# Transformer layer on eight cores: two token tiles in turn on the first value-weight quarters, matmuls on zeros at the start, another order between attention and inner layer, and spills ahead of weight loads

## The diff under test

Tile 1 of the tokens takes each of the first value-weight quarters in turn with tile 0: `x` of tile 1 is loaded behind the first quarter, and TensorE's program runs tile 0's and tile 1's passes mixed. TensorE runs matmuls on zeros (`first_warm`, 26, 4 and 8 of them) ahead of and between the first passes. The identity matrix comes with `x` of tile 0 in one load and GpSimd copies it out; GpSimd also sets the ones in `v_st` and the zeros. GpSimd makes three low weight parts after tile 1 is normalised, where one of them came after it before. VectorE's order at the start is written out anew. Between attention and inner layer, one half of tile 0's residual goes behind the statistics of tile 1, tile 1's residual goes ahead of tile 0's second root, the low parts of the normalised tiles go behind all normalising, and the 14 and 6 matmuls ahead of the two transposes become 18 and 2. `spill` is issued ahead of `load_wqk`. The core of the diff:

```diff
@@ -50,7 +50,8 @@
 EARLY = 2
 RAW, GU_RING, WD_RING, H_RING = 6, 4, 8, 8
 LAG, LATE = 2, 8
-KEEP_WARM = (14, 6)
+FIRST_WARM = (26, 4, 8)
+KEEP_WARM = (18, 2)
 EPS = 1e-5
 SCALE = HD ** -0.5
 EXACT = 1 << 12
...
@@ -159,7 +160,8 @@
         o_hi_at = cursor[0]
         o_hi = sb("o_hi", [P, KC, QW], F32R)
         o_lo = sb("o_lo", [P, KC, QW], F32R)
-        x_in = [sb(f"x_in{t}", [P, DIM], F32, at=probs_at + 4 * KB * t) for t in range(TT)]
+        x0_ident = sb("x0_ident", [P, DIM + P], F32, at=probs_at)
+        x_in = [x0_ident[:, 0:DIM]] + [sb(f"x_in{t}", [P, DIM], F32, at=probs_at + 512 + 4 * KB * t)[:] for t in range(1, TT)]
         wv2_raw = sb("wv2_raw", [P, KC, N], F32, at=o_hi_at)
 
 
...
@@ -202,8 +204,8 @@
         gu_bank = bank[3:7]
         y_banks = [bank[5:7], [bank[7], bank[0]]]
 
-        c_in, ident_loaded, rows_in, rows_k = sem("c_in"), sem("ident_loaded"), sem("rows_in"), sem("rows_k")
-        const_ready, ones_ready, chain = sem("const_ready"), sem("ones_ready"), sem("chain")
+        c_in, ident_ready, rows_in, rows_k = sem("c_in"), sem("ident_ready"), sem("rows_in"), sem("rows_k")
+        const_ready, ones_ready, chain, zeros_ready = sem("const_ready"), sem("ones_ready"), sem("chain"), sem("zeros_ready")
         var_ready, rstd_ready = sem("var_ready"), sem("rstd_ready")
         x0_loaded = [sem(f"x0_loaded{n}") for n in range(OH)]
         x_loaded = [sem(f"x_loaded{t}") for t in range(1, TT)]
...
@@ -311,13 +313,12 @@
                                      qk_dram[s][b][:, part, :].rearrange("(h d) t -> d h t", d=HD)).then_inc(stacked[s][b], 16)
 
             for n in range(OH):
-                sp.dma_start(x_in[0][:, n * N:(n + 1) * N], x[0:P, n * N:(n + 1) * N]).then_inc(x0_loaded[n], 16)
-            sp.dma_start(ident[:], ident_in).then_inc(ident_loaded, 16)
-            load_wv(0, KC // 2 - 1)
+                sp.dma_start(x0_ident[:, n * N:n * N + (N, N + P)[n]], x0[:, n * N:n * N + (N, N + P)[n]]).then_inc(x0_loaded[n], 16)
+            load_wv(0, 1)
             for t in range(1, TT):
-                sp.dma_start(x_in[t][:], x[t * P:(t + 1) * P, :]).then_inc(x_loaded[t - 1], 16)
+                sp.dma_start(x_in[t], x[t * P:(t + 1) * P, :]).then_inc(x_loaded[t - 1], 16)
                 if t == 1:
-                    load_wv(KC // 2 - 1, KC // 2)
+                    load_wv(1, KC // 2)
             for n in range(RING):
                 load_wqk(n)
             sp.dma_start(bias_qk[:], b_qk).then_inc(c_in, 16)
...
@@ -334,8 +335,8 @@
                 sp.dma_start(k_stack[b][3 * HD:3 * HD + 2, :, :].rearrange("p h t -> p (h t)").bitcast(F32),
                              k_rows_dram).then_inc(rows_k, 16)
             for item in range(PRE):
+                spill(item)
                 load_wqk(item + RING)
-                spill(item)
                 gather(item)
 
             for m in range(HEADS):
...
@@ -418,15 +419,17 @@
 
         @block.tensor
         def _(pe):
-            pe.wait_ge(ident_loaded, 16)
-
             def values(half, t, first, last, dst):
 
                 order = [(pair, c) for pair in range(PASSES) for c in range(KC)]
+                if half == 0 and t < 2:
+
+                    order = [(pair, 2 * k + e) for k in range(KC // 2) for pair in range(2) for e in range(2)]
+                    order += [(2, 2 * k + e) for k in range(KC // 2) for e in range(2)]
                 if half == 0 and t == 0:
 
-                    order = [(pair, 2 * k + e) for k in range(KC // 2) for pair in range(2) for e in range(2)]
-                    order += [(2, 2 * k + e) for k in (0, 1, 3, 2) for e in range(2)]
+                    lows = order[4 * KC // 2:]
+                    order = order[0:12] + lows[0:2] + order[12:16] + lows[2:]
                 for r in range(first, last):
                     pair, c = order[r]
                     if half == 0 and pair < 2 and c % 4 == 0:
...
@@ -476,13 +479,29 @@
                         tr.then_inc(x_tr, 1)
 
 
+            def first_warm(count):
+                for _ in range(count):
+                    nc.tensor.matmul(proj_bank[0][:, 0:QW], q_stack[1][:, 0, 0:P], q_stack[1][:, 0, :], start=True, stop=True)
+
+            pe.wait_ge(zeros_ready, 1)
+            first_warm(FIRST_WARM[0])
+            pe.wait_ge(ident_ready, 1)
             transpose_x(0)
-            for t in range(TT - 1):
-                wait(pe, v_lo_ready, t - 1)
-                cut = VP // 2 if t else VP - KC // 2
-                values(0, t, 0, cut, v1_banks[t % 2])
-                transpose_x(t + 1)
-                values(0, t, cut, VP, v1_banks[t % 2])
+            first_warm(FIRST_WARM[1])
+            values(0, 0, 0, 4, v1_banks[0])
+            first_warm(FIRST_WARM[2])
+            values(0, 0, 4, 8, v1_banks[0])
+            transpose_x(1)
+            values(0, 0, 8, 18, v1_banks[0])
+            values(0, 1, 0, 4 * KC // 2, v1_banks[1])
+            values(0, 0, 18, VP, v1_banks[0])
+            values(0, 1, 4 * KC // 2, VP - KC // 2, v1_banks[1])
+            transpose_x(2)
+            values(0, 1, VP - KC // 2, VP, v1_banks[1])
+            pe.wait_ge(v_lo_ready, 1)
+            values(0, 2, 0, VP // 2, v1_banks[0])
+            transpose_x(3)
+            values(0, 2, VP // 2, VP, v1_banks[0])
             pe.wait_ge(xt_hi_ready, 2 * TT)
             pe.wait_ge(xt_lo_ready, 2 * TT)
             queries_keys(0, 0, QK)
...
@@ -730,11 +749,15 @@
                 nc.scalar.activation(qk_f[s][:], proj_bank[s][:, 0:w], ACT.Identity, bias=bias_qk[:, col:col + 1],
                                      scale=-SCALE if s == 0 else 1.0).then_inc(qk_out, 1)
 
-            for k in range(KC // 2):
-                if k < 2:
-                    x_high(0, k)
+            for k in range(2):
+                x_high(0, k)
                 split_wv(k)
-            for t in range(1, TT):
+            split_wv(2)
+            x_high(1, 0)
+            split_wv(3)
+            x_high(1, 1)
+            values_high(0, 0)
+            for t in range(2, TT):
                 for k in range(2):
                     x_high(t, k)
                 values_high(0, t - 1)
...
@@ -943,26 +966,34 @@
                 nc.vector.tensor_scalar(x_mean[:, t:t + 1], mean_var[:, norm % STATS, 0:1], 1.0, None, ALU.mult).then_inc(x_mean_ready, 1)
 
             nc.vector.memset(neg_half[:], -0.5).then_inc(const_ready, 1)
-            norm = statistics(halves_of(x_in[0]), [(loaded, 16) for loaded in x0_loaded])
+            def input_stats(t):
+                return statistics(halves_of(x_in[t]), [(loaded, 16) for loaded in x0_loaded] if t == 0 else [(x_loaded[t - 1], 16), ()])
+
+            def low_half_x(t, k):
+                low_half(x_banks[t % 2], xt_hi, xt_lo, t, k, xt_hi_ready, xt_lo_ready)
+
+            norm = input_stats(0)
             normalize(x_in[0], x_in[0], norm, xn_ready)
             keep_mean(norm, 0)
-            nc.vector.memset(v_st[0][:, :, :, 2, :].bitcast(F32), 1.0).then_inc(ones_ready, 1)
-            for t in range(TT):
-
-                if t + 1 < TT and t > 0:
-                    norm = statistics(halves_of(x_in[t + 1]), [(x_loaded[t], 16), ()])
-                low_rows(x_banks[t % 2], xt_hi, xt_lo, t, xt_hi_ready, xt_lo_ready)
-                if t == 0:
-                    norm = statistics(halves_of(x_in[t + 1]), [(x_loaded[t], 16), ()])
-                if t + 1 < TT:
-                    normalize(x_in[t + 1], x_in[t + 1], norm, xn_ready)
-                if t + 1 == TT - 1:
-                    keep_mean(norm, 1)
-                if t == 0:
-                    low_wv(0, KC // 2 - 1)
-                    nc.vector.memset(v_st[1][:, :, :, 2, :].bitcast(F32), 1.0).then_inc(ones_ready, 1)
-                if t >= 1:
-                    values_low(0, t - 1)
+            low_half_x(0, 0)
+            norm = input_stats(1)
+            low_half_x(0, 1)
+            normalize(x_in[1], x_in[1], norm, xn_ready)
+            for k in range(2):
+                low_half_x(1, k)
+            low_wv(0, KC // 2 - 1)
+            norm = input_stats(2)
+            normalize(x_in[2], x_in[2], norm, xn_ready)
+            values_low(0, 0)
+            norm = input_stats(3)
+            for k in range(2):
+                low_half_x(2, k)
+            normalize(x_in[3], x_in[3], norm, xn_ready)
+            keep_mean(norm, 1)
+            values_low(0, 1)
+            for k in range(2):
+                low_half_x(3, k)
+            values_low(0, TT - 2)
             dve.wait_ge(c_in, 16 * 5)
             nc.vector.tensor_scalar(bias_qk[:, 0:GROUPS], bias_qk[:, 0:GROUPS], -SCALE, None, ALU.mult).then_inc(const_ready, 1)
             values_low(0, TT - 1)
...
@@ -1074,12 +1105,11 @@
                 link(nc.vector.bn_aggr(mean_var[:, n, :], bn[:, n].rearrange("p a s -> p (a s)")))
                 nc.vector.tensor_scalar(var_eps[:, n:n + 1], mean_var[:, n, 1:2], EPS, None, ALU.add).then_inc(var_ready, 1)
 
-            def residual(t):
```

(62 more changed lines are left out.)

## What the kernel has to compute

```python
def attn(x, w_qkv, b_qkv, w_out, b_out):              # x 4 x 512 x 1024
    q, k, v = split(x @ w_qkv.T + b_qkv)              # 32 heads of 32
    scores = q @ k.T / sqrt(32) + slopes * positions  # causal mask
    return softmax(scores) @ v @ w_out.T + b_out
def ffn(x, ...):                                      # int32 weights, 2752 wide
    return ((silu(x @ w_gate.T * s_gate) * (x @ w_up.T * s_up)) @ w_down.T) * s_down
x = x + layernorm(attn(layernorm(x)))
x = x + layernorm(ffn(layernorm(x)))
```

## Where the time went without the edit

| | before |
|---|---|
| median of 3 runs (lowest to highest) | 360.13 us (359.92 to 360.81) |
| time of the profiled execution | 359.31 us |
| its span, slowest core | 357.5 us (cores 356.3 to 357.5) |
| granted TensorE clock, by core | 0.989 to 0.997 |
| TensorE busy | 331.9 us, 93% |
| VectorE, ScalarE, GpSimd busy | 247.5, 212.2, 133.1 us |
| chain that ended last | PE 75%, DVE 9%, DMA 4%, ACT 4%, issue 3%, POOL 3% |

### Profiler output for the unedited kernel

The page is one execution under the profiler, slowest core; times in us unless marked ns, Lnnn a source line. Parts: engine busy times, 40 slices in busy tenths (PEclk is TensorE's granted clock), DMA queues, the critical chain, the costliest instruction groups (busy, mean ns, idle before and its releaser), DMA issues.

```text
span 357.5 us, 6092 instructions; the slowest of 8 cores (356.3 to 357.5 us)
## 1 busy us (share of the span) xinstructions
PE 331.9 (93%) x2116; PEld 294.6 (82%) x2116; DVE 247.5 (69%) x457; ACT 212.2 (59%) x369; POOL 133.1 (37%) x117
## 2 busy tenths in 40 slices
PE   1799999999999999999979997899999999999991
PEld 1578888888898888898868876799999999999980
DVE  4496144546566656868787868899977686778655
ACT  1532153556465657677889866748867566576322
POOL 0659369735366552759868402300000000000002
PEclk9999999999999999999999999999999999999997
DMA  6993386577354353768789143999999998830003
GB/s 190 317 309 134 121 214 158 159 250 206 94 151 144 137 160 105 203 226 202 242 220 334 59 169 112 295 317 344 335 346 341 361 323 279 297 124 2 0 3 122
DMA packets 25276, 72.43 MB, mean 203 GB/s; under 512 B 3429, under 2 KB 8693, under 8 KB 22550
## 3 DMA queue, kind: packets, MB, share of 16 engines
q1 hardware_dynamic: 25242, 71.99, 63.7%
HBM read 64.64 MB, written 7.42 MB: 202 GB/s over the span
## 4 chain that ended last, share of the span: by engine, by line
PE 75%; DVE 9%; DMA 4%; ACT 4%; issue 3%; POOL 3%; SPq 0%; DVEq 0%; ACTq 0%; POOLq 0%
PE bank L635 23%; PE bank L464 15%; PE bank L672 10%; PE bank L440 9%; PE bank L588 6%; PE bank L569 5%; PE bank L511 4%; PE bank L561 3%; POOL wv_lo L1236 2%; DMA k_stack<-qk_dram 2%; DVE probs L1028 2%; ACT pt_hi L777 1%; DMA qk_dram<-qk_parts 1%; DVE o_lo L1016 1%; DVE bn L896 1%
## 5 line engine op out<-in xcount | busy, mean ns | idle before, releaser
L1216 POOL TENSOR_TENSOR rstd<-var_eps,neg_half 128x1 f32<-128x1 f32 x10 | 5.5, 550 | 148.2 <-DVE var_eps L899 131.9
L1053 DVE TENSOR_TENSOR pt_lo<-bank,pt_hi 128x256 fp32r<-128x256 f32 x64 | 35.5, 558 | 25.2 <-ACT pt_hi L777 23.9
L983 DVE TENSOR_REDUCE w_max<-gu_raw 128x1 f32<-128x1024 int32 (+1 forms) x44 | 52.2, 1190 | 0.0
L635 PE MATMUL bank<-yt_hi,gu_hi 128*128 128x256 f32 x344 | 48.2, 283 | 0.3 <-ACT yt_hi L806 0.3
L635 PE MATMUL bank<-yt_lo,gu_hi 128*128 128x256 f32 x344 | 48.3, 283 | 0.0
L635 PEld LDWEIGHTS bank<-yt_hi,gu_hi 128*128 128x128 f32 x344 | 45.5, 191 | 2.1 <-issue 0.5
L794 ACT ACTIVATE gu_hi<-gu_raw 128x1024 fp32r<-128x1024 int32 (+1 forms) x44 | 45.0, 1030 | 1.9 <-DMA gu_raw<-in_w_gu 1.2
L1028 DVE CUSTOM_DVE_ANT_0 probs<-bank,mask 128x256 f32<-128x256 f32 x64 | 33.0, 553 | 18.7 <-PE bank L561 18.6
L635 PEld LDWEIGHTS bank<-yt_lo,gu_hi 128*128 128x128 f32 x344 | 44.3, 192 | 0.0
L770 ACT ACTIVATE probs<-probs,neg_max 128x256 f32<-128x256 f32 x64 | 37.4, 610 | 8.7 <-DVE neg_max L1028 7.4
L1243 POOL TENSOR_TENSOR w_lo<-w_raw,w_hi 128x1024 fp32r<-128x1024 f32 x16 | 38.5, 2409 | 1.3
(11 more groups left out here) (108 smaller groups left out, 685.4 us busy)
## 6 DMA issues: line engine op xcount, KB each, us to landing
gu_raw<-in_w_gu SPq DMA_DIRECT2D x21, 1024.0 KB, 11.3
wd_raw<-in_w_down SPq DMA_DIRECT2D x22, 512.0 KB, 12.6
w_raw<-in_w_qk SPq DMA_DIRECT2D x16, 512.0 KB, 4.9
k_stack<-qk_dram SPq DMA_DIRECT2D x24, 256.0 KB, 5.7
wv_raw<-in_w_v SPq DMA_DIRECT2D x8, 512.0 KB, 12.4
qk_dram<-qk_parts SPq DMA_DIRECT2D x16, 256.0 KB, 2.4
wo_raw<-in_w_out SPq DMA_DIRECT2D x8, 512.0 KB, 5.7
q_stack<-qk_dram SPq DMA_DIRECT2D x24, 128.0 KB
```

What stands on the lines that cost most here:

```text
L635: mm = nc.tensor.matmul(dst, ws[:, w if whole else 0, c, :], ys[:, c, :], start=(k == 0 and c == 0 and (whole or w == 0)), stop=(k == (2 i ...
L983: nc.vector.tensor_reduce(w_max[:, 3 * j + w:3 * j + w + 1], src, AX.XY if w < 2 else AX.X, ALU.max, apply_absolute_value=True).then_inc(s ...
L1053: nc.vector.tensor_tensor(pt_lo[n % 2][at], tr_bank[i][:, 0:WIDTH[i]].rearrange("p (j q) -> p j q", q=P), pt_hi[n % 2][at].bitcast(F32), A ...
```

## Measured

The edit hardly moved the run time (-0.44%).

| | before | after |
|---|---|---|
| median of 5 runs each | 360.5 us | 358.67 us |
| ratio after to before, 95% interval | | 0.9956 (0.9941 to 0.9971) |
| profiled execution, its slowest span | 359.31, 357.5 us | 358.98, 357.2 us |
| spans of the eight cores | 356.3 to 357.5 us | 352.7 to 357.2 us |
| mean of the eight spans | 356.9 us | 354.4 us |

The account below looks back on a forecast made before the run. The prediction took TensorE to carry most of the chain, unfed at the start and at the handover to the inner layer. Gains of 1.7 + 0.2 + 1.6 = 3.5 us turn 360.13 into 356.6 us, range 354.6 to 358.9.

Parts of the forecast that it names:

- The start begins the projections 1.7 us earlier: Kernel start: query and key projections begin near 32.7 us instead of 34.41, 1.7 us gained.
- the sum: Start: from 16.5 us, value matmuls 13.2 and transposes 1.8 us, ending near 31.5; 1.2 us of waiting gives 32.7.
- GpSimd's third low weight part: Start: three low parts after tile 1's normalising, 2.7 to 3.3 us each; the third near 23 us costs about 1.2.
- The matmuls on zeros: Start: zeros ahead of the early slow value matmuls (0.40 us each) remove about 1.7 us if nothing else waits.
- An earlier start shifts everything behind it: Between start and handover: TensorE carries most of the chain, so an earlier start moves all that follows.
- The spills ahead of the weight loads bring 0.2 us: Before the first scores: spills ahead of weights shorten transfers, but TensorE's filler is about as long; 0.2 us gained.
- The handover brings 1.6 us: Attention to inner layer: a residual half (0.7 us) and low parts move back; inner layer at 226.2, not 227.82.
- The time moves as one core's chain does: Whole kernel: gains along TensorE's chain sum to 3.5 us and carry to the time, 360.13 to 356.6 us.
- The rival that the forecast named: Start: GpSimd's low parts 3 us later eat the gain, weight loads delayed; near 361.5 us; slower by over 0.3%: 0.04.

## Looking back

### Why the forecast missed

The main cause: of the 2.2 us that TensorE's projections begin earlier, 1.2 us are lost ahead of the first attention scores, where TensorE waits for the keys' way through device memory (stored, then gathered in another layout), and the slowest core loses more. That way got slower by the change itself: on the mean of the cores the key store is issued 1.5 us earlier than before, and yet the keys land 0.5 us later. GpSimd splits three weight items (10.5 us) before it splits the first queries, and begins them 2 us later than before; so the query store, the weight load now behind it and the query gather are issued in the 3.4 us right ahead of the key store, and from the first key store's issue to the key gather it is 6.5 us (core 0, and the mean) or 7.1 us (core 6) where it was 4.45 on core 0 and 4.0 on the mean. With the queries split ahead of the third weight item, and nothing else changed, the kernel took 355.38 us, 1.2% under the kernel before in place of 0.4%, and no core waited over 0.27 us.

Step by step:

- **The start begins the projections 1.7 us earlier.** 2.2 us on the mean, so the sum was near, but in part by luck. It took the last weight quarter as usable at 16.5 us and 58 value matmuls and 16 transposes behind it without a wait; core 0 ran 60 and 16 from 16.17 to 31.95 us. It charged 1.2 us for GpSimd's third low weight part, expected near 23 us; that part ended at 21.8 us (three in 8.1 us), and the ten low passes that could have waited for it took 2.5 us where ten without a wait take 2.3. The matmuls on zeros were said to remove 1.7 us (a figure beside the sum, not in it); without them the projections began 0.75 us later. The first passes that they speed up end at data that is not there yet: on five of the eight cores TensorE now waits 0.6 to 1.2 us for the second weight quarter's high part. And that nothing waits for the fourth token tile was assumed without a reason: it holds because GpSimd now waits until that tile is normalised. Without GpSimd's wait VectorE takes 3.33 us for two halves in place of 0.99, and the projections begin at 33.67 us, only 0.4 us ahead of before. The kernel before had the same 3.37 us.
- **An earlier start shifts everything behind it.** This is the step that failed. Ahead of the first scores the kernel before had little room: on the slowest core TensorE's filler ended 0.28 us before the keys came, and on the mean of the cores the keys lay ready for 1.6 us. The filler, the other projections that TensorE runs between the first key projection and the first scores, has a fixed length, 13.9 us (42.6 to 56.5 us before, 40.3 to 54.2 us after, on core 0), so there it now ends 2.3 us earlier. The key store goes out earlier too, but behind a pile of other transfers, and the keys land 0.5 us later: the room is used up and TensorE waits 1.1 us on the mean. The forecast had itself said that the filler there is about as long as the transfers, but used it only to size the gain from the spills, not to ask what an earlier start would meet.
- **The spills ahead of the weight loads bring 0.2 us.** With the old order put back in the new kernel the time was 359.73 us, so they bring about 1.4 us there; what the old order does is to put a 512 KB load right ahead of the key store. But for the first load the new order costs time: it waits for GpSimd's split and then goes out 2 us ahead of the key store. With that one load ahead of its spill again and the others behind, the kernel took 356.55 us.
- **The handover brings 1.6 us.** From VectorE's first statistics of the second tile (217.38 before, 218.80 on the slowest core after) to the first inner matmul it was 10.44 and is 8.82 us: 1.6 us. With the old order between attention and inner layer put back, the kernel took 360.34 us, 0.5% more. This term held in mechanism and size: the second tile's statistics take 0.65 us less from their start to their end, where 0.7 was forecast for the residual half that went behind them.
- **The time moves as one core's chain does.** The forecast summed on one core, but the time is that of the slowest of eight. The waits ahead of the first scores were 0 to 2.24 us, and on the core with the longest wait the granted clock then fell to 0.57 for 4 us, which cost 1.5 us more by the handover. Before, without waits, the cores lay within 1.2 us of each other; after, 4.5.

The rival that the forecast named, low value-weight parts too late on GpSimd, did not come, as the ten low passes show. GpSimd was late one stage further on.

One page bears on the pile of transfers. The Trainium skill, in "DMA: Bandwidth & Descriptors", section "Queues, rings and completion order", states that each DMA engine consumes the descriptors of a ring in ring order. The trace agrees: on the new kernel's core 6 the fourth weight load, the two key stores and the fifth load, issued in this order (40.55, 42.78, 43.48, 43.86), land in this order (46.9, 49.9, 50.6, 51.7). From the key store's first issue to the gather it was 7.1 us with the query store, a weight load and the query gather in the 3.4 us ahead of it, and 4.0 us with nothing in the 2.2 us ahead (the queries split first). But the order on the queue is not all: with the query gather and a weight load in the 1.8 us ahead it was 6.4 us (the old order of loads put back), and with the same two in the 2.3 us ahead 4.45 us (the kernel before). No run tells these two apart.

What stays open, then, is how much of the wait on a core is due to its own queue and how much to the seven others, which move the same data at the same time; it was not tried, and waits of one kernel differ by 2 us between cores with the same program.

### What to carry to other kernels

Where a stage ends with two things of nearly the same length, a filler on one engine and a chain of transfers, an earlier start of the filler is worth only the room between the two until the chain ends earlier too (here 1.6 us on the mean, and none on the slowest core): list what each link of the chain waits for, and which helper engine stands ahead of it with work that is not yet needed. Put the work that feeds a transfer before the work that feeds a later matmul, and leave room between a bulk load and a store that someone waits for (4.0 us from the store to its gather with room, 6.5 without). On several cores, count the slowest: a stage without slack turns small differences into waits, and a wait can cost twice, by itself and by the clock after it.

### What the runs showed of the hardware

- VectorE's normalising of two halves took 3.33 us beside GpSimd's weight split, and 0.99 us with GpSimd waiting. Nearly all of it fell on the second half, which ran from 27.65 to 30.2 us and ended just behind GpSimd's low part (27.53 to 29.94 us). The Trainium skill, "SBUF — State Buffer", section "SBUF: two separate sides", states that a VectorE instruction in a two-port mode and a GpSimd instruction take a shared port pair in turn, each for its whole length. By that rule VectorE waits for the 2.4 us instruction to end, and the trace agrees; which mode the normalising ran in, it does not show.
- A fall of TensorE's granted clock after a wait comes on some cores and not on others: at 2.24 us of wait yes (core 6, after) and at 1.64 us no (core 0, after); but with the handover put back yes after 1.08 us and, a little later, 0.54 us more (core 5), and no after 2.10 us (core 7).
- From 10 to 15 us the clock column read 1.00 on core 0 of the kernel before, while value matmuls took 0.43 us each, start to start, and 0.23 us later on, also at 1.00. There the spacing of the matmuls tells the speed and the column does not.
